# The last stage with features in partitions, layer norm by matrix products, and experts on 64-wide tiles of the array

**Profile.** How to read it: one execution, slowest core, us unless ns; L and a number is a source line. 1 busy time by engine, 2 the same in 40 slices (tenths; PEclk the granted TensorE clock), 3 DMA queues, 4 the chain that set the end, 5 groups by cost and what they waited for, 6 DMA issues and landing times.

```text
span 988.3 us, 12797 instructions
## 1 busy us (share of the span) xinstructions
PE 749.5 (76%) x4038; PEld 562.3 (57%) x4038; DVE 699.0 (71%) x1489; ACT 334.5 (34%) x853; POOL 503.2 (51%) x526
## 2 busy tenths in 40 slices
PE   2377575766757767676676776677889999999998
PEld 2365474665557557566555655666557455455554
DVE  6687877968878787786887788778676573582422
ACT  1142233224224213223321422422342653654443
POOL 3677777777777777777777777773000000000000
PEclk8578988778988888888888878789999998999999
DMA  5243343343343334334334333331000000000000
GB/s 209 83 146 107 102 148 103 100 149 105 102 134 115 101 101 149 106 101 144 106 101 146 103 106 101 106 104 50 1 1 1 1 11 11 11 11 11 12 11 22
DMA packets 27941, 82.24 MB, mean 83 GB/s; under 512 B 8816, under 2 KB 8896, under 8 KB 26640
## 3 DMA queue, kind: packets, MB, share of 16 engines
q0 software_dynamic: 24896, 67.35, 22.7%
q1 hardware_dynamic: 3024, 14.63, 3.9%
HBM read 79.58 MB, written 2.36 MB: 83 GB/s over the span
## 4 chain that ended last, share of the span: by engine, by line
POOL 49%; PE 26%; issue 17%; DVE 6%; ACT 1%; POOLq 0%; DMA 0%; DVEq 0%; ACTq 0%
POOL gath L658 49%; PE b_w L378 5%; PE b_k L352 5%; PE b_v L359 5%; PE b_smp L364 2%; PE b_smp L787 1%; PE b_w L373 1%; PE b_aux L327 1%; PE b_aux L331 1%; PE b_aux L312 1%; PE b_aux L315 1%; PE b_aux L729 1%; PE b_aux L338 1%; PE b_aux L708 0%; PE b_aux L323 0%
## 5 line engine op out<-in xcount | busy, mean ns | idle before, releaser
L658 POOL DMA_INDIRECT gath<-x_pairs,row x512 | 493.4, 964 | 163.4 <-issue 155.4
L829 PE MATMUL b_smp<-w_early,gathw 128*128 128x128 f32 x1024 | 179.4, 349 | 155.7 <-DVE gathw L1314 155.7
L829 PEld LDWEIGHTS b_smp<-w_early,gathw 128*128 128x128 f32 x1024 | 160.0, 183 | 187.2 <-DVE gathw L1314 146.2
L1314 DVE TENSOR_TENSOR gathw<-gath,b_w 128x2048 f32<-128x2048 f32 x64 | 146.4, 2287 | 116.3 <-DMA gath<-x_pairs,row 115.6
L883 ACT ACTIVATE smpT<-b_smp 128x512 f32<-128x512 f32 x64 | 38.1, 596 | 296.8 <-PE b_smp L829 296.8
L840 PE MATMUL b_k<-w_early,smpT 128*128 128x128 f32 x512 | 111.0, 301 | 33.3 <-DVE h_all L1225 21.7
L840 PEld LDWEIGHTS b_k<-w_early,smpT 128*128 128x128 f32 x512 | 85.2, 208 | 50.0 <-ACT smpT L883 48.4
L608 DVE TENSOR_TENSOR gath<-gath,b_smp 128x512 f32<-128x512 f32 x54 | 37.1, 687 | 99.6 <-ACT gath L456 98.7
L841 PE MATMUL b_v<-w_early,smpT 128*128 128x128 f32 x512 | 105.8, 291 | 0.0
L841 PEld LDWEIGHTS b_v<-w_early,smpT 128*128 128x128 f32 x512 | 84.7, 208 | 0.0
L1219 DVE TENSOR_REDUCE ho<-av 128x64 f32<-128x512 f32 x66 | 64.8, 982 | 0.0
(11 more groups left out here) (290 smaller groups left out, 1131.1 us busy)
## 6 DMA issues: line engine op xcount, KB each, us to landing
xref<-x_ref SPq DMA_DIRECT2D x9, 1024.0 KB, 4.9
gath<-x_pairs,row POOLq DMA_INDIRECT x512, 2.7
tokens_out<-h_all SPq DMA_DIRECT2D x9, 256.0 KB, 2.0
w_late<-late SPq DMA_DIRECT2D x1, 2145.0 KB
w_early<-early SPq DMA_DIRECT2D x1, 616.0 KB, 3.6
txt_cat<-txt_table,txt_row POOLq DMA_INDIRECT x5, 3.3
txt_cat<-type_table,txt_i POOLq DMA_INDIRECT x5, 3.2
txt_i<-txt_idx SPq DMA_DIRECT2D x1, 5.0 KB, 5.6
```

The source lines that it names most:

```text
L658: pool.indirect_dma_start(dst, None, table, bass.IndirectOffsetOnAxis(ap=index.bitcast(U32), axis=0), engine_sem=index_used).then_inc(done ...
L829: last = pe.matmul(b_smp[:, j * 128:(j + 1) * 128], gathw[:, c % 2, k, j * 128:(j + 1) * 128], ident, is_transpose=True, start=(k == 0), s ...
L1314: dve.tensor_tensor(gathw[:, c % 2, :, :].rearrange("p k (n c) -> p n k c", n=POINTS), gath[:, c % RING, :, :].rearrange("p n (k c) -> p n ...
```

**Starting point.**

| | us |
|---|---|
| median of 3 runs | 990.04 (987.97 to 991.23) |
| the profiled execution's own time | 990.11 |
| its span in the trace | 988.3 |
| busy: TensorE, VectorE, ScalarE, GpSimd | 749.5, 699.0, 334.5, 503.2 |
| share of the chain that ended last: GpSimd, TensorE, issue, VectorE | 49%, 26%, 17%, 6% |
| granted clock of TensorE, 150 to 600 us and 850 to 950 us | 0.85 and 1.00 of full |

**Task.**

```python
def _lmm(Ws, bs, x):                       # L = 2
    for i in range(L):
        x = x + jax.nn.silu(x @ Ws[i] + bs[i])
    return x
...
retrieved = _lmm(nWs, nbs, queries)        # queries = layernorm(h) @ Wq
...
def _L0_ffn_ref(features, ...):            # E = 6 experts, 2 of them per token
    rh = jax.nn.relu(features @ router_w1 + router_b1)
    expert_logits = jax.nn.softmax(rh @ router_w2 + router_b2, axis=-1)
    top_w, top_i = jax.lax.top_k(expert_logits, TOP_K)
    routing_weights = jax.nn.softmax(top_w, axis=-1)
    h1 = jax.nn.relu(jnp.einsum('bsd,edh->bseh', features, expert_w1) + expert_b1)
    h2 = jax.nn.relu(jnp.einsum('bseh,ehf->bsef', h1, expert_w2) + expert_b2)
    expert_out = jnp.einsum('bsef,efo->bseo', h2, expert_w3) + expert_b3
    sel = jnp.take_along_axis(expert_out, top_i[:, :, :, None], axis=2)
    return jnp.sum(sel * routing_weights[..., None], axis=2)
...
h = h + retrieved
h = h + _L0_ffn_ref(_layernorm(h), ...)
```

**Change tried.** The query product is joined by a second one (`hq`) that writes the tokens themselves, turned, plus the query into `h_all`; so the last stage holds both with features in partitions. The residuals are added there, the mean is taken off by a product with a centring matrix (`ce`), the variances come from products with an averaging matrix (`va`), and the reciprocal roots are spread over the features and turned by products (`rb`). A unit is now one pair of experts on a whole slot: `l1` on two tiles of 64 rows, `l2` and `l3` on four tiles of 64 x 64 each. Slots enter in batches of 1, 2, 3 and 3, with the place of every step in a table of 31 rounds. The filler products of the last stage's opening are gone. The output is written with features in partitions and turned on the host.

```diff
-        UNITS = 2 * EPAIRS
-        GUNITS = GROUP * UNITS
-        e1_bank, e2_bank, r_bank, y_bank = b_k, b_v, b_smp, b_w
+        UNITS = EPAIRS * SLOTS
+        ROUNDS = UNITS + 4
+        BATCH = [[0], [1, 2], [3, 4, 5], [6, 7, 8]]
+        e1_bank, e2_bank, r_bank, y_bank = b_kv, [b_v[1], b_smp], b_w, b_aux[2]
+        PE_ROUNDS = {-1: ([("z1", 0), ("z1", 1), ("z1", 2), ("z1", 3), ("z2", 0), ("z1", 4), ("z2", 1), ("z2", 2), ("ce", 0), ("z1", 5), ("va", 0), ("ce", 1), ("ce", 2), ("va", 1), ("rb", 0), ("va", 2)], [], []),
+                     0: ([("rh", 0), ("z2", 3)], [], []),
+                     1: ([("rb", 1), ("rb", 2)], [("lg", 0)], []),
...
+                     21: ([("r3", 6), ("r3", 7)], [], [("r3", 8)])}
...
+                elif name == "ce":
+                    pe.wait_ge(h2_done, n)
+                    last = pe.matmul(dst[:, :], par("centre"), h_of(s), start=True, stop=True)
+                elif name == "va":
+                    for j in range(PAIRS):
+                        last = pe.matmul(dst[:, 2 * j:2 * j + 2], ZB[s % SETS][:, j * 128:(j + 1) * 128], par("average"),
+                                         start=True, stop=True)
+                elif name == "rb":
+                    for j in range(PAIRS):
+                        last = pe.transpose(dst[:, j * 128:(j + 1) * 128],
+                                            spread[:, s - BATCH[BATCH_OF[s]][0], j * 128:(j + 1) * 128], ident)
...
+            def l1(t):
+                s, p = t // EPAIRS, t % EPAIRS
+                pe.wait_ge(u2_done, s + 1)
+                after(pe, e1_done, t)
+                for b in range(2):
+                    last = pe.matmul(e1_bank[:, b * COLS:(b + 1) * COLS], par("ew1")[half[b], p * P:(p + 1) * P],
+                                     q_of(s)[half[b], :], start=True, stop=True)
+                last.then_inc(l1_made, 1)
+            def l2(t, x):
+                p = t % EPAIRS
+                pe.wait_ge(e1_done, t + 1)
+                after(pe, e2_done[x], t)
+                for k in range(2):
+                    b = k if x == 0 else 1 - k
+                    last = pe.matmul(e2_bank[x][half[k], :], par("ew2")[half[x], p * C:(p + 1) * C],
+                                     e1[half[x], t % 2, b * COLS:(b + 1) * COLS], start=True, stop=True)
+                last.then_inc(l2_made[x], 1)
+            def r(t, x):
+                e = 2 * p + x
+                pe.wait_ge(cread("r3"), s + 1)
...
+                pe.matmul(r_bank[:, :], sel_b[:, e * P:(e + 1) * P], rout3T[0:ROUT, s % GROUP, :],
+                          start=True, stop=True).then_inc(r_made[x], 1)
+            def l3(t, x):
...
+                for k in range(2):
+                    last = pe.matmul(y_bank[half[k], :], par("ew3")[half[x], p * P + k * C:p * P + (k + 1) * C],
+                                     e2r[half[x], t % 2, x ^ k, :], start=False,
+                                     stop=(x == 1 and p == EPAIRS - 1), skip_group_check=True)
+                last.then_inc(l3_half if x == 0 else l3_made, 1)
...
+            for t in range(ROUNDS):
+                if t < UNITS:
+                    l1(t)
+                c1_part(t, 0)
+                if 3 <= t < UNITS + 3:
+                    r(t - 3, 0)
+                if t >= 4 and (t - 4) % EPAIRS == 0:
+                    eb3((t - 4) // EPAIRS)
+                if t >= 4:
+                    l3(t - 4, 0)
+                if 1 <= t <= UNITS:
+                    l2(t - 1, 1)
+                    l2(t - 1, 0)
+                if t >= 4:
+                    l3(t - 4, 1)
+                c1_part(t, 1)
+                if 3 <= t < UNITS + 3:
+                    r(t - 3, 1)
+                c1_part(t, 2)
-            for m in range(GUNITS + 2):
-                for name, k in PE_WITHIN.get(m, []) + PE_ROUNDS.get(m, []):
-                    keep_busy({("z1", 2): 2, ("u2", 0): 24}.get((name, k), 1 if name in ("z2", "rt") else 0))
-                    c1(name, k, 0)
-            keep_busy(13)
...
+                if name in ("g1", "g2"):
...
+                    act.activation(TH[s % SETS][:, :], cbank[(z, s)][:, :], ACT.Tanh, bias=hnb[:, layer:layer + 1], scale=0.5)
+                    act.activation(ZB[s % SETS][:, :], cbank[(z, s)][:, :], ACT.Identity, bias=hnb[:, layer:layer + 1],
+                                   scale=0.5).then_inc(cread(z), 1)
...
+                    act.activation(e1[:, t % 2, :], e1_bank[:, :], ACT.Relu,
+                                   bias=par("eb1")[:, t % EPAIRS:t % EPAIRS + 1]).then_inc(e1_done, 1)
...
+                        act.activation(e2[:, u % 3, x, :], e2_bank[x][:, :], ACT.Relu,
+                                       bias=par("eb2")[:, e:e + 1]).then_inc(e2_done[x], 1)
...
+                        dve.tensor_tensor(e2r[:, u % 2, x, :], e2[:, u % 3, x, :], r_bank[:, :], ALU.mult
+                                          ).then_inc(e2r_done[x], 1)
...
+                elif name == "hq":
+                    tokens, turn = (T["sq"], par("unscale")) if order is AUX else (h_all[:, SLOTS, :], ident)
+                    pe.matmul(dst[:, :], par("mq"), T["uT"][:, :], start=True, stop=False, skip_group_check=True)
+                    for j in range(PAIRS):
+                        cols = slice(j * 128, (j + 1) * 128)
+                        last = pe.matmul(dst[:, cols], tokens[:, cols], turn, start=False, stop=(j == PAIRS - 1),
+                                         skip_group_check=True)
```

More of the change, by code:

```diff
@@ L51 @@
 RING = 4
+ROUT = 2 * 3 * EXPERTS
 PRIME = 8
@@ L261, in build @@
         cread = lambda n: sem(f"read_c_{n}")
[L263 to L267, removed]
+        TH = [T[n] for n in ("sg1", "sg2", "lr", "s1", "s2", "d2")]
+        ZB = [T[n] for n in ("k1", "dp", "dz2", "res", "dz1", "sq")]
+        SI = [T[n] for n in ("u", "k0", "uT", "d1", "k1t", "dz2t")]
@@ L269, in h_of, with after @@
         def h_of(slot):
-            return h_all[:, bass.ds(slot, 1), :].rearrange("p a n -> p (a n)")
+            return h_all[:, slot, :]
         def q_of(slot):
[L274 to L280, removed]
+            return q_all[:, slot, :]
+        def after(eng, event, n):
+            if n > 0:
+                eng.wait_ge(event, n)
@@ L282, in phase3_sync @@
         def phase3_sync(sp):
-            with sp.Fori(0, SLOTS) as s:
-                sp.wait_ge(y_done, s + (PRIME + 1))
-                sp.dma_start(out[bass.ds(s, 1)].rearrange("a p n -> (a p) n"), h_of(s)).then_inc(stored, 16)
+            for s in range(SLOTS):
+                sp.wait_ge(y_done, s + 1)
+                sp.dma_start(out[s], h_of(s)).then_inc(stored, 16)
             sp.wait_ge(stored, 16 * SLOTS)
@@ L299, in phase23_tensor, with c1 @@
             pe.wait_ge(updated, 1)
[L301 to L310, removed]
+            def c1(name, s):
+                n = s + 1
+                at = CAUX.index((name, s))
+                if at >= 2:
+                    before, sb_ = CAUX[at - 2]
+                    pe.wait_ge(u2_done if before == "rb" else cread(before), sb_ + 1)
+                dst = cbank[(name, s)]
@@ L311, in c1 @@
                 if name == "z1":
-                    last = pe.matmul(dst[:, :], nw[:, 0, :], q_of(slot), start=True, stop=True)
+                    last = pe.matmul(dst[:, :], nw[:, 0, :], q_of(s), start=True, stop=True)
                 elif name == "z2":
[L314 to L317, removed]
+                    pe.wait_ge(k1_done, n)
@@ L328, in c1 @@
+                    last = pe.matmul(dst[0:2 * RH, :], par("rw1"), q_of(s), start=True, stop=True)
                 elif name == "lg":
@@ L330, in c1 @@
                     for j in range(PAIRS):
-                        last = pe.matmul(dst[:, j * 12:(j + 1) * 12], rhT[:, k % 2, j * 128:(j + 1) * 128],
+                        last = pe.matmul(dst[:, j * 12:(j + 1) * 12], rhT[:, s % 2, j * 128:(j + 1) * 128],
                                          par("rw2", 2 * RH), start=True, stop=True)
                 elif name == "r3":
[L334 to L343, removed]
@@ new lines, in c1 @@
+                    b = BATCH_OF[s]
+                    pe.wait_ge(thrice_done, b + 1)
+                    for j in range(PAIRS):
+                        last = pe.transpose(dst[:, :].bitcast(BF16)[0:3 * ROUT, j * 128:(j + 1) * 128],
+                                            thrice[:, (s - BATCH[b][0]) * PAIRS + j, :, :].rearrange("p k e -> p (k e)"),
+                                            ident_b[:, :])
+                last.then_inc(cmade(name), 1)
+            half = [slice(0, C), slice(C, P)]
@@ new lines, in r, with eb3 @@
+            def r(t, x):
+                s, p = t // EPAIRS, t % EPAIRS
+                e = 2 * p + x
+                pe.wait_ge(cread("r3"), s + 1)
+                if x == 0:
+                    after(pe, e2r_done[1], t)
+                else:
+                    pe.wait_ge(e2r_done[0], t + 1)
```

(253 more changed lines are left out.)

321 lines of the change are left out of this document (81 added, 240 removed), and 34 rows, old and new, of tables (DVE_ROUNDS, PE_ROUNDS).

**Effect.** Faster: a run takes 7.2% less time than it did.

The changed kernel takes 917.71 us (median of 4 runs, 916.74 to 919.13) against 989.0 us before; the ratio is 0.9284, 95% interval 0.9265 to 0.9304. The profiled execution took 917.15 us, its span is 915.3 us.

The account below looks back on a forecast made before the run. GpSimd's gathers were taken to bound the kernel up to about 700 us, and TensorE the last stage behind its opening. From 990 us, 15 off for the opening, 48 off for the expert pairs and 3 added gave 930, range 888 to 982.

Parts of the forecast that it names:

- the gathers: Up to about 700 us, GpSimd's gathers set the time; the added product and copy per image cost 3 us.
- The opening of the last stage: Start of the last stage, 727.0 to 767.2 us: one slot passing the chain alone takes 25 us, 15 saved.
- preparation: On TensorE in the last stage: next slots' work and the bias product take about 1.8 us per pair of units.
- two products at a time: Last-stage expert pair on TensorE: products overlapping in twos take 5.0 us, or 6.8 with preparation.
- full overlap: Last-stage expert pair on TensorE: each group of tiles fully side by side takes 3.3 us, 5.1 with preparation.
- the middle value: Last-stage time per expert pair taken as 6.3 us, saving 27 x 1.8 = 48 us.
- three engines in fixed order would wait for each other: In the last stage, ScalarE and VectorE cease to be idle and wait with TensorE; 6.3 us a pair taken.
- The sum: Whole kernel: 990 - 15 - 48 + 3 = 930 us.
- The way to the other side: Last-stage tiles run one after another: 84 us more against 15 saved, near 1060 us; slower given 0.13.

**Why the prediction was right.**

The main cause of the 71.3 us (989.0 to 917.7) is that TensorE, which limits the last stage, now runs the experts' products on several tiles of its array at once. With the experts put back on whole-array products and all else of the change kept, the kernel took 978.5 us, 60.8 us more; with only the first expert layer put back, 939.2 us. The rest of the change leaves 11.6 us, since most of its shorter opening (19.5 us) is given back in a longer tail (16.2).

Point by point:

- That the gathers set the time up to about 700 us and hide the added query product held. The prediction allowed 3 us for it; the last stage's first product starts at 726.7 us in place of 727.0. Four kernels with the same loop reach that point at 724.9 to 728.7 us, so any cost is lost in the scatter.
- The opening of the last stage was put at 25 us after 40, 15 saved; it lasts 20.5 us, 19.5 saved. With three slots sharing the first root and routing, the kernel took 21.5 us more, but only 3.2 us of that in the opening; 11.3 us more passed until the first selection (the product that spreads the routing weights), which waited for the routing. Letting a slot enter alone thus pays, more behind the opening than in it, for the one placing of the steps that was tried. The other 16 us of the opening come with the new layout and without the filler products; no run takes these two apart.
- That a pair of experts on one slot (a round) costs about 1.8 us of preparation beside its products, and that products on tiles go side by side, held. The prediction took 6.3 us for a round, between two products at a time (6.8) and full overlap (5.1). The first to the last `l1` lie 142.4 us apart over 26 steps, 5.5 us each; a round without preparation takes 3.8, so preparation is 1.7. This is the term that was mis-sized: between the first and the last `l1` 69.2 us were saved and not 48. The reason given for the middle value, that three engines in fixed order would wait for each other, did not come true: TensorE was busy 138.7 of 142.1 us there. Padding the first layer's products so that they follow one another added 21.5 us, near 27 times the 0.76 us that the trace shows for the product itself: nothing else hid it.
- The sum left out the tail. The new pipeline is four rounds deep, and behind the last `l1` selections, multiplications and products of one slot wait for each other with nothing beside them: 23.2 us against 7.0, 16.2 us given back. With the experts on whole-array products the tail is 22.5 us, so it belongs to the depth and not to the tiles. From 902 us on the granted clock is 0.50, the lower of its two levels (1.2 and 2.4 GHz); it falls while TensorE waits 0.93 us for VectorE for the third time since 893 us. The four `l3` products of a round then take 4.0 us, where the same four took 2.2 at full clock (from 898.75 us); over the last two rounds that is about 4 of the 16 us. What brought the clock down is not shown: with whole-array products TensorE waited 0.93 us for VectorE three times as well, and its clock stayed at 1.00.
- 930 us came near 917.7 because these misses partly cancel, which is luck: 21 us too little saved in the rounds and 4.5 in the opening, 3 too much for the loop, 16 nowhere counted for the tail. From the first `l1` to the last addition the prediction's 27 rounds of 6.3 us make 170 us, and 165.6 were measured, as rounds of 142.4 and a tail of 23.2.
- The way to the other side, tiles one after another with 1060 us, did not come about: four tiles start their first passes within 0.02 us.

The Trainium skill, "TensorEngine Tiling (Array Packing)", Key Properties, states that tiles work independently; the trace agrees, with those four starts. The same section states that a change of the tiling mode drains the engine. The traces agree, if each change of a product's rows and columns is taken for a change of mode, which they do not name: it adds about 0.1 us. Two last passes of the first expert layer, at full clock, in the kernel with the experts on whole-array products; the first has a product of the same shape behind it, the second one of 128 x 64:

```profile
804.52 0.59 PE L397 MATMUL b_kv<-q_all,w_late 128*128 128x512 f32 x1
804.95 0.60 PE L371 MATMUL b_aux<-w_early,xrefw 128*128 128x128 f32 x4
...
811.75 0.59 PE L397 MATMUL b_kv<-q_all,w_late 128*128 128x512 f32 x1
812.27 0.64 PE L375 MATMUL b_aux<-q_all,w_late 128*64 128x512 f32 x1
```

The next product starts 0.43 us behind the first and 0.52 behind the second. Between the first and the last `l1` the shape (rows and columns rounded up to 32, 64 or 128) changes 110 times in the changed kernel, 160 times in the kernel before and 164 times with whole-array experts. By an estimate from these counts, about 5 of the 60.8 us are fewer changes of shape, and the rest products side by side.

**What to carry to other kernels.**

Where TensorE is the limit and a product uses 64 rows or 64 columns of the array, it can pay to give the halves to independent products: here that brought 60.8 of 71.3 us. Estimate such a change by full overlap of the tiles (5.1 us a round here, 5.5 measured) and then look for the next engine; with ScalarE and VectorE busy two thirds of the time (92.6 and 94.6 of 142.1 us), fixed order alone did not make TensorE wait here. A deeper pipeline has to be paid once at its end, so count its rounds behind the last piece of work, and allow for a lower clock there.

**What the runs showed of the hardware.**

Products on different row halves did not keep to program order. With the second layer's two pairs swapped, the pair on rows 64 to 127 started 0.88 us ahead of the pair on rows 0 to 63 that stands before it in the program, and the time did not grow (915.7 and 917.7 us). The Trainium skill, "TensorE: Matmul & The Clock Gate", The mechanism, states that products keep program order in start and end; here that held within a row half only, and the measurement decides.

Two products on the same 64 rows but different columns, with nothing on the other rows, overlap too: in the tail, at full clock, the two first passes of such a pair start 0.01 us apart (from 898.75 us), and the pair's share of the chain of waits is 1.03 us (898.82 to 899.85), where two products of 0.86 us in a row would take 1.72.
